# Six-pass graph network kernel: five on-chip gather columns, bins ranked in pairs, group-ordered row numbers and bf16 parts in attention

**Trace summary.** The page is one execution under the profiler, slowest core; times in us unless marked ns, Lnnn a source line. Parts: engine busy times, 40 slices in busy tenths (PEclk is TensorE's granted clock), DMA queues, the critical chain, the costliest instruction groups (busy, mean ns, idle before and its releaser), DMA issues.

```text
span 13996.3 us, 350673 instructions
## 1 busy us (share of the span) xinstructions
PE 9664.9 (69%) x80168; PEld 9199.1 (66%) x80169; DVE 9534.0 (68%) x37878; ACT 4249.6 (30%) x12450; POOL 10090.3 (72%) x10294
## 2 busy tenths in 40 slices
PE   0000002778757777678787799999677777899999
PEld 0000002777757777677777699999566665899999
DVE  7881003777768887777776566666888888666666
ACT  1000000000000000000000466666577775566665
POOL 3777775777767777677777677777477776777776
PEclk9995556888868888788888555555788887555555
DMA  0110112333311111111111111111111111111111
GB/s 24 26 26 24 26 26 43 47 47 46 46 38 42 41 41 43 35 30 26 27 26 27 26 27 27 27 27 27 23 30 30 30 30 26 30 26 26 26 26 27
DMA packets 973490, 436.40 MB, mean 31 GB/s; under 512 B 731615, under 2 KB 819807, under 8 KB 972418
## 3 DMA queue, kind: packets, MB, share of 16 engines
q0 software_dynamic: 329280, 316.62, 11.7%
q10 hardware_dynamic: 520512, 70.69, 2.9%
q1 hardware_dynamic: 123522, 47.30, 1.4%
HBM read 382.81 MB, written 44.50 MB: 31 GB/s over the span
## 4 chain that ended last, share of the span: by engine, by line
PE 42%; POOL 21%; issue 14%; DVE 9%; DVEq 5%; ACT 4%; DMA 2%; ACTq 1%; POOLq 0%; SPq 0%
PE bank L1868 14%; POOL area L561 11%; POOL packed L539 10%; PE bank L1944 7%; PE bank L1936 6%; PE bank L1846 6%; PE bank L1927 4%; DVEq L420 3%; DMA area<-table,idx 2%; PE bank L1918 2%; PE bank L2029 1%; ACT OHT L1624 1%; ACT ZR L1615 1%; DVE area L608 1%; ACT ZR L1618 1%
## 5 line engine op out<-in xcount | busy, mean ns | idle before, releaser
L561 POOL DMA_INDIRECT area<-table,idx x8722 | 8551.9, 980 | 3168.0 <-issue 2395.8
L1868 PE MATMUL bank<-area,OHT 128*128 128x192 bf16 x14700 | 1960.1, 260 | 802.2 <-DVE OHT L904 802.2
L539 POOL DMA_INDIRECT packed<-area,slab_pos x1568 | 1538.2, 981 | 682.5 <-issue 494.5
L1671 ACT ACTIVATE OHB<-bank,const 128x512 bf16<-128x512 f32 x150 | 103.1, 687 | 6157.6 <-PE bank L1856 4882.2
L1868 PEld LDWEIGHTS bank<-area,OHT 128*128 128x128 bf16 x14700 | 1412.7, 110 | 837.2 <-DVE OHT L904 811.9
L1846 PE MATMUL bank<-area,OH 128*128 x9984 | 1617.3, 291 | 432.1 <-DVE ACC L974 356.9
L1868 PE MATMUL bank<-area,V 128*128 128x192 bf16 x14112 | 1877.6, 259 | 0.0
L874 DVE TENSOR_SCALAR OH<-const,DL,W 128x128 f32<-128x128 f32 x4992 | 1572.3, 362 | 314.0 <-SPq L510 239.8
L1846 PEld LDWEIGHTS bank<-area,OH 128*128 128x128 f32 x9984 | 1455.7, 211 | 492.1 <-issue 475.7
L1944 PE MATMUL bank<-ZR,OH 128*128 128x65 f32 x7040 | 1691.1, 419 | 65.2 <-DVE ZR L1180 64.4
L1944 PEld LDWEIGHTS bank<-ZR,OH 128*128 128x128 f32 x7040 | 1604.2, 333 | 95.7 <-issue 71.3
(11 more groups left out here) (318 smaller groups left out, 16038.9 us busy)
## 6 DMA issues: line engine op xcount, KB each, us to landing
area<-table,idx POOLq DMA_INDIRECT x8722, 2.4
area<-packed ACTq DMA_DIRECT2D x440, 64.0 KB
area<-packed ACTq DMA_DIRECT2D x832, 32.0 KB
area<-in_payload SPq DMA_DIRECT2D x98, 256.0 KB
packed<-area,slab_pos POOLq DMA_INDIRECT x1568
SRC<-area ACTq DMA_DIRECT2D x800, 1.0 KB
table<-area SPq DMA_DIRECT2D x6, 1690.0 KB, 5.4
idx<-SRC SPq DMA_DIRECT2D x588, 8.0 KB
```

Source lines behind the costliest of these rows:

```text
L539: pool.indirect_dma_start(out=packed_rows, out_offset=bass.IndirectOffsetOnAxis(ap=slab_pos[:, h, c:c + 1], axis=0), in_=slab[:, h, c, :], ...
L561: pool.indirect_dma_start(out=(GA if kind == ATT else G)[:, slot * 2 * BODY + 2 * q + c, :], out_offset=None, in_=table, in_offset=bass.In ...
L1868: o = pe.matmul(ps_rows[c // 2][:, c % 2 * 3 * D:(c % 2 + 1) * 3 * D], tile_hot(tile)[:, c * P:(c + 1) * P], table_parts[:, tile, :, :].re ...
```

**Old kernel.**

- time, median of 3 runs: 13984.94 us (13981.93 to 13988.19)
- the profiled execution's own time: 13998.15 us, span 13996.3 us
- busy, share of the span: PE 69%, PE weight load 66%, DVE 68%, ACT 30%, POOL 72%
- chain of waits, by engine: PE 42%, POOL 21%, issue 14%, DVE 9%, DVE queue 5%
- ordering of the edges: to about 2220 us
- convolution passes: about 2240 to 7735 us
- attention, MLP, attention: about 7800 to 9860, 9930 to 11750, 11900 to 13970 us

**Reference program.**

```python
h = relu(layernorm(x));  x = x + hgcn(h)          # 3 layers, each: node maths, then
    agg = segment_sum(edge_weight[:, None] * ht[edge_col], edge_row)
h = relu(layernorm(x));  x = x + attention16(h)   # e = leaky_relu(er[dst] + el)
    ex = exp(e - segment_max(e, dst)[dst]); alpha = ex / segment_sum(ex, dst)[dst]
    h = segment_sum(x_t[src] * alpha[:, None], dst); out = layernorm(h + bias)
h = relu(layernorm(x));  x = x + edge_mlp(h)      # relu([x[src], x[dst], ea] @ W1 + b1) @ W2 + b2
h = relu(layernorm(x));  x = x + attention3(h)    # el[src] + er[dst], softmax by dst, z[src]
```

**Change tried.**

- Ranking takes two bins at a time, with their steps interleaved, where one bin's steps followed each other; the item tables are made and stored after the second of the six pieces, not before the first.
- In the convolution passes five of the 32 columns of a chunk are formed on chip, not four: 27 indirect DMAs per chunk for 28, one-hots of 640 columns for 512, 245 row products per chunk for 196. Five tiles go with each of the first ten items, where four went with thirteen.
- Source numbers are read from `packed` in group order by one DMA per chunk and turned into row numbers on VectorE; the 16 small ScalarE DMAs per chunk are gone. The unpacking runs two chunks ahead, not five, and the first table is stored straight from the accumulator's tile.
- In attention the node's score and shift are split into three bf16 parts each, so that `to_edges` is one bf16 product of six columns for one float32 product of two; VectorE splits the shift (two more small operations per item) and sums the parts (one more).

```diff
 PLACED = [2, 3, 5, 9, 15, 15]
+TABLES_AT = 2
...
-AHEAD = 5
-ON_CHIP = 4
+AHEAD = 2
+ON_CHIP = 5
 ON_CHIP_E = 2
 RING_E = 7
-SLOTS = 8
+SLOTS = 6
+TILES_C = 5
...
         def need_rows(eng, n, quad, u, i):
 
-            if u % 4 == 2 or (u == 0 and isinstance(i, int)):
-                eng.wait_ge(rows_here, (quad[(u + 2) // 4 if u else 0] & 1023) + (ROWS_BEFORE[n] + 1))
+            if u % 4 == 1 or (u == 0 and isinstance(i, int)):
+                eng.wait_ge(rows_here, (quad[(u + 3) // 4] & 1023) + (ROWS_BEFORE[n] + 1))
...
             for j in range(len(PLACED)):
+                if j == TABLES_AT:
+                    sp.wait_ge(sched_made, 2)
...
                 sp.dma_start(table.rearrange("(p t) c -> p (t c)", p=P),
-                             Y[:, :, :].rearrange("p t c -> p (t c)")).then_inc(table_stored, 16)
+                             (Y if n else ACC)[:, :, :].rearrange("p t c -> p (t c)")).then_inc(table_stored, 16)
...
                     if n == 0:
-                        sp.wait_ge(src_in, i * (16 * BODY) + 16 * BODY)
+                        sp.wait_ge(src_made, i + 1)
...
-                            for c in range(2):
+                            for c in range(1 if kind == GCN and q == fetched(n) - 1 else 2):
...
-            item_counts(9, cum_a)
-            item_words(groups_a, cum_a, 9, NGA - 1, sched_ai[:, :])
-            item_counts(8, cum)
-            item_words(groups, cum, 10, NGR - 1, sched_i[:, WORD_OF, :])
...
-            reduce64(sched_f[:, 0, :], before)
-            tt(sched_f[:, 0, :], groups, sched_f[:, 0, :], ALU.add)
-            own.wait()
-            v.tensor_scalar(sched_i[:, FIRST_OF, :], sched_f[:, 0, :], float(NG - 1), 2.0, ALU.min, ALU.mult).then_inc(sched_made, 1)
-            v.memset(itmp[:, :, :], 0).then_inc(sched_made, 1)
-
-
...
             c1 = 0
-            for units in PLACED:
+            for j, units in enumerate(PLACED):
+                if j == TABLES_AT:
...
+                    own.wait()
+                    v.tensor_copy(grp[:, 0:1], floors[:, 0:1]).then_inc(sched_made, 1)
+                    v.memset(itmp[:, :, :], 0).then_inc(sched_made, 1)
                 c0, c1 = c1, c1 + units * 2 * SLAB
                 here = slice(c0, c1)
-                ps_mask, ps_scan = bank[3][:, 0:c1 - c0], bank[4][:, 0:c1 - c0]
+                width = [P, c1 - c0]
+                ps_mask, ps_scan = [[bank[k + 2 * c][:, 0:c1 - c0] for c in range(2)] for k in (3, 4)]
+
+                def ranks_of(bins_at):
+
+                    one = [bins[:, bass.ds(b, 1)] for b in bins_at]
+                    carry = [base[:, bass.ds(b, 1)] for b in bins_at]
+                    each, back = range(len(bins_at)), len(bins_at) - 1
+                    for c in each:
+                        own.wait(back)
+                        own.count(v.tensor_scalar(ps_mask[c], bucket[:, here], one[c], None, ALU.is_equal))
+                    for c in each:
+                        own.wait(back)
+                        own.count(v.tensor_tensor_scan(ps_scan[c], ones[:, 0:1].to_broadcast(width), ps_mask[c],
+                                                       carry[c], ALU.mult, ALU.add))
+                    for c in each:
+                        own.wait(back)
+                        own.count(v.scalar_tensor_tensor(ps_mask[c], bucket[:, here], one[c], ps_scan[c],
+                                                         ALU.is_equal, ALU.mult))
+                    for c in each:
+                        own.wait(1 if c else back)
+                        own.count(v.tensor_tensor(rank[:, here], rank[:, here], ps_mask[c], ALU.add))
+                        own.count(move(carry[c], ps_scan[c][:, c1 - c0 - 1:c1 - c0]))
+
+                own.wait()
                 at0 = own.n
-                with v.Fori(0, NB) as b:
-                    own.n = b * 5 + at0
-                    one, carry = bins[:, bass.ds(b, 1)], base[:, bass.ds(b, 1)]
...
-                own.n = at0 + 5 * NB
+                with v.Fori(0, NB // 2) as b:
+                    own.n = b * 10 + at0
+                    ranks_of([b * 2, b * 2 + 1])
+                own.n = at0 + 10 * (NB // 2)
+                if NB % 2:
+                    ranks_of([NB - 1])
...
                     if u == 0:
                         v.wait_ge(code_ready, i + (n * (NCH + 1) + 1))
-                    for tile in range(u * TILES_A_STEP, min((u + 1) * TILES_A_STEP, T)):
+                    for tile in range(u * TILES_C, min((u + 1) * TILES_C, T)):
                         need(v, tile_used, j + max(tile - SLOTS + 1, 0))
                         v.tensor_scalar(tile_hot(tile), code, float(tile), None, ALU.is_equal).then_inc(tile_ready, 1)
 
...
 
                     v.wait_ge(tile_used, i * T + (n * NCH * T + T))
                     need(v, agg_ready, i * BODY + gb)
-                    for k in range(ON_CHIP // 2):
-                        q = BODY - ON_CHIP // 2 + k
+                    for k in range(2):
                         got = ps_rows[k][:, 0:6 * D].rearrange("p (s k c) -> p s c k", s=2, k=3)
-                        v.tensor_reduce(G[:, on_chip_col(i, q), 0:D], got, AX.X, ALU.add).then_inc(taken[k], 1)
+                        v.tensor_reduce(G[:, on_chip_col(i, BODY - 2 + k), 0:D], got, AX.X, ALU.add).then_inc(taken[k], 1)
...
-                    move(pair[:, r, 0:1], small["er"][:, bass.ds(t, 1)]).then_inc(b_done, 1)
+                    move(words6[:, r, 0:4], er4[:, bass.ds(t, 1), :].rearrange("p a k -> p (a k)")).then_inc(b_done, 1)
...
                 def shift(g, r, u):
-                    last, first = pair[:, (r - 1) % 8, 1:2], RESw[:, u + LAG:u + LAG + 1]
+                    last, first = words6[:, (r - 1) % 8, 4:5], RESw[:, u + LAG:u + LAG + 1]
+                    now, rest = words6[:, r, 4:5], words6[:, r, 5:6]
                     v.wait_ge(a_done, g * 3 + (3 * kb + 3))
-                    need(v, shift_ready, g + kb)
+                    need(v, last_made, g + kb)
                     need(v, dm_done, g + (kb - 6))
-                    v.scalar_tensor_tensor(pair[:, r, 1:2], last, first, sr["a2"][:, r:r + 1],
-                                           ALU.max, ALU.min).then_inc(shift_ready, 1)
+                    v.scalar_tensor_tensor(now, last, first, sr["a2"][:, r:r + 1], ALU.max, ALU.min).then_inc(last_made, 1)
+                    yield
+                    v.wait_ge(last_made, g + (kb + 1))
+                    v.tensor_tensor(rest, now, upper(now), ALU.subtract).then_inc(split_made, 1)
+                    yield
+                    v.wait_ge(split_made, g + (kb + 1))
+                    v.tensor_tensor(words6[:, r, 6:7], rest, upper(rest), ALU.subtract).then_inc(shift_ready, 1)
+                    yield
 
                 def exponents(g, r):
 
-                    e0 = g * 2 + 2 * kb
-                    nodes_of = ps_e[r % 2][:, 0:2 * CA].rearrange("p (s k) -> p k s", k=2)
+                    e0 = g * 3 + 3 * kb
                     v.wait_ge(of_edge, g + (kb + 1))
-                    v.tensor_tensor(u_[:, r, :], EL[:, r, :], nodes_of[:, 0, :], ALU.add).then_inc(e_done, 1)
+                    v.tensor_reduce(both[:, r % 2, :, :], ps_e[r % 2][:, 0:6 * CA].rearrange("p (s n k) -> p s n k", n=2, k=3),
+                                    AX.X, ALU.add).then_inc(e_done, 1)
                     yield
                     v.wait_ge(e_done, e0 + 1)
+                    v.tensor_tensor(u_[:, r, :], EL[:, r, :], both[:, r % 2, :, 0], ALU.add).then_inc(e_done, 1)
+                    yield
+                    v.wait_ge(e_done, e0 + 2)
                     v.scalar_tensor_tensor(w_[:, r, :], u_[:, r, :], slope, u_[:, r, :],
                                            ALU.mult, ALU.max).then_inc(e_done, 1)
                     yield
                     need(v, p_ready, g + (kb - 7))
-                    v.wait_ge(e_done, e0 + 2)
-                    v.tensor_tensor(arg_[:, r, :], w_[:, r, :], nodes_of[:, 1, :], ALU.add).then_inc(arg_ready, 1)
+                    v.wait_ge(e_done, e0 + 3)
+                    v.tensor_tensor(arg_[:, r, :], w_[:, r, :], both[:, r % 2, :, 1], ALU.add).then_inc(arg_ready, 1)
                     yield
...
-                    local = DL[:, at].rearrange("p (g s) -> p g s", s=2)
-                    own.count(v.scalar_tensor_tensor(local, tile_of, -float(P), local, ALU.mult, ALU.add))
-                    own.count(v.tensor_scalar(itmp[:, 1, :], buf[:, :, SRC_AT].bitcast(I32), 7, None,
-                                              ALU.logical_shift_right))
-                    own.count(v.tensor_scalar(itmp[:, 0, :], buf[:, :, SRC_AT].bitcast(I32), P - 1, None,
-                                              ALU.bitwise_and))
-                    own.wait()
-                    v.scalar_tensor_tensor(SRCI[:, at], itmp[:, 0, :], float(TP), itmp[:, 1, :],
-                                           ALU.mult, ALU.add).then_inc(unpacked, 1)
```

(167 more changed lines are left out.)

90 lines of the change are left out of this document (45 added, 45 removed).

**Forecast.** The prediction took GpSimd's indirect DMAs to set the pace where the change acts. Its gains, 50 (ordering) + 45 (first-pass start) + 115 (convolution passes) + 100 (attention) = 310 us, gave 13,675 us, between 13,560 and 13,830 us.

**Outcome.** Change in run time: +3.4%.

The changed kernel takes 14468.67 us, median of 8 runs (14463.27 to 14471.72), against 13986.78 us (13980.91 to 13989.93): ratio 1.0345, 95% interval 1.0333 to 1.0356. It is slower by 482 us. The profiled execution took 14465.61 us, span 14463.8 us.

A forecast was written before the change was run, and what follows sets the result against it.

The forecast's parts named there:

- adding the new work to busy shares: Convolution passes: TensorE's 29 us busy plus 4.0 us for 49 row products gives 33 us, within GpSimd's 34.6 us a chunk.
- 115 us won in the convolution passes: One on-chip column more, one gather fewer per chunk: 50 us each in first and third pass, 15 in the second.
- GpSimd's saving: Convolution passes: one column fewer to gather in each of 147 chunks, worth 188 us if GpSimd stays the bound.
- The reason for giving the second pass only 15 us: Second convolution pass: VectorE, 80% busy as it unpacks for attention, was put above 35 us a chunk with wider one-hots.
- The strongest way to a slower kernel: Convolution passes: VectorE and TensorE become the bound, 37 us a chunk, 484 us lost against 195 won, 14,270 us; slower: 0.05.
- ordering and the start of the first pass: Before and early in the first convolution pass: 50 us from paired bins and moved tables, 45 us from less early unpacking.
- the two attention passes: Attention: with bf16 parts TensorE keeps up with GpSimd and the tail shrinks by 50 us in each pass, 100 us.

**Why the prediction was wrong.**

The forecast was 13,675 us; the kernel takes 14,469 us. **The main cause: the fifth column formed on chip costs 695 us. It lengthens a serial loop of TensorE and VectorE over each chunk, which then sets the pace in all three convolution passes, and GpSimd waits.** With that column alone undone the changed kernel takes 13,774 us, and the column alone on the kernel before gives 14,665 us against 13,980 us.

**The step that failed: adding the new work to busy shares.** The forecast took TensorE's busy 81% of the 35.9 us in which GpSimd makes a chunk's 28 gathers as 29 us, added 4.0 us for 49 more products, and found 33 us, below GpSimd's 34.6 us with 27 gathers. It did likewise for VectorE, and counted 115 us won in the convolution passes. The price of a product was right, 0.0825 us (25 in 2.06 us). But the other 19% were not free. A chunk is a stretch in which products and sums keep TensorE full, and then a tail in which VectorE takes the rows, adds the last items one after another and reads the next chunk's registers, without a product to overlap, since the next chunk's products begin only then. The period is the sum of both. In the second pass it was a constant 34.15 us before (34.0 to 34.8 us from chunk to chunk) with TensorE busy 75% and VectorE 80%, and its chain of waits had no GpSimd in it: no slack at all. With five columns it is 41.07 us: the stretch of products grew from 22.9 to 26.6 us, the tail from 11.2 to 14.4 us. The forecast rested on the chain of waits of the third pass only; in the 80 us from 6690 us that one did pass through gathers and their landing, for 18% of its time, but through TensorE for 64%.

A chunk means two things in these numbers. GpSimd gathers 49 chunks in a pass, the two other engines work through 52 chunks of items. Per chunk of items GpSimd needs 33.8 us with 28 gathers and 32.6 us with 27. So before the change the two were nearly equally long in the second pass (33.8 and 34.15 us), and work added to TensorE and VectorE there could only lengthen it.

**What makes up the 6.9 us.** 49 products at 0.0825 us are 4.0 us. Of the other 2.9 us, 1.8 us are layout: the change gives five tiles to each of ten items, so six items follow the last product and not three. Four tiles at each of 13 items, with the same products, gave periods of 37.5, 39.3 and 34.7 us for 38.6, 41.1 and 36.8 us, and 14,223 us, 246 us less. The last 1.1 us were not taken apart; the slower first products (below) and one more reduction of 0.35 us in the tail are candidates. Leaving out nearly all of the fifth column's products brought 388 to 544 us; making the one-hots 512 columns wide again brought 8 us. So TensorE's products, not the wider one-hots, are the pace of the stretch, though at the 2.07 us a step that are left without the fifth column VectorE is full as well.

**Why the passes differ.** The second pass unpacks the attention data on VectorE in the tail; its period is 4.3 us longer than the third's with five columns. In the third pass the loop of four columns was hidden behind the gathers. If I take the same 4.3 us off 34.15 us, that loop was about 30 us, an estimate; with one gather fewer and nothing in its place the third pass ran at 32.5 us, GpSimd's pace, so it was not longer than that. Five columns bring it to 36.8 us, over GpSimd. The first pass, with its own unpacking, lies between, at 38.6 us.

**GpSimd's saving itself was sized well.** One gather fewer per chunk was put at 188 us if GpSimd set the pace of all three passes; the forecast counted 50, 15 and 50 us. With a gather left out and nothing done instead, the kernel without the fifth column went from 13,774 to 13,649 us: 125 us, of which 66 us in the first pass, none in the second and 64 us in the third (the stages after them took some us more). That is the most the change could have won there; the work that takes the gather's place turns it into a loss of 695 us. The reason for giving the second pass only 15 us has a slip: VectorE's 80% of 35.9 us and 3.2 us for wider one-hots make 32 us, and not above 35 us, so by its own method the second pass had room like the others. That the second pass won nothing has another cause, the constant 34.15 us of its loop.

**The strongest way to a slower kernel was named rightly, mis-sized and given 0.05.** It had TensorE and VectorE as the bound at 37 us a chunk in all passes, 14,270 us. The periods became 38.6, 41.1 and 36.8 us.

**The other terms.** The forecast had 95 us for ordering and the start of the first pass; the first gather comes 148 us earlier. Scattering begins 53 us earlier (169.5 to 116.7 us) and ends 72 us earlier (2221.1 to 2149.2 us), and the first gather follows it by 8 us where it took 84 us. For the two attention passes it had 100 us; they won 61 us. TensorE went from 346 to 263 busy us in 350 us, but GpSimd did 277 and does 275 DMAs in them: there it stays the pace, and only what follows the last gather shrinks (144 to 101 us before the MLP's first gather). These parts together, with the fifth column undone, are a kernel of 13,774 us, 1.5% faster than before; no run separates them from one another.

**What to carry to other kernels.**

An engine's idle share is slack only if its idle time can be filled: before moving work onto it, follow the chain of waits over one iteration in each stage, and see whether the idle time is a serial tail. A constant period from iteration to iteration, with the supposed bottleneck missing from the chain, says that the loop itself is the pace. When work must be spread over an iteration, end it as late as its consumer allows, so that little of the other engine's work follows it uncovered.

**What the runs showed of the hardware.**

- TensorE's granted clock falls to 0.50 (1.2 GHz) in the tail of a chunk, in which it was partly idle, and the first products of the next run at that level: in the chunks shown 25 take 4.18 us, where later ones, at 1.00 (2.4 GHz), take 2.06 us. That is 2.1 us with five columns and 1.4 us with four (2.74 for 1.32 us). Over all 147 chunks of the changed kernel the first 25 products and the sum behind them took 3.8 to 4.8 us, where later ones take 2.48 us. The Trainium skill, TensorE: Matmul & The Clock Gate, section Back-to-back issue gap, gives N/2.4 + 2.5 ns for the gap of a warm matmul by itself; for 192 columns that is 82.5 ns, an estimate from its formula. It says that in a stream of weight loads and products the formula gives too little at small N; here such a stream has 2.06/25 = 82.4 ns, no more than the formula. For a cold matmul the same section of the Trainium skill gives N/1.2, 160 ns by estimate, near the 167 ns measured (4.18/25).
- With fewer products the clock can cost more: in the profile without the fifth column's products the tail ran at 0.50, the ten records that spread the next chunk's numbers took 2.24 us for 1.17 us, and the tail was 12.2 us (6639.51 to 6651.67) for 10.1 us.
- A VectorE one-hot of 640 bf16 columns takes 355 ns and one of 512 takes 312 ns: 43 ns for 128 columns, where I had estimated 65 ns.
- A float32 product of the transposed one-hot to two columns left two records with a median of 352 ns; the bf16 product of six columns leaves one, with a median of 167 ns, at the same clock of 0.50.
